# An audio tower with attention and a routed feed-forward: counts of expert pairs made on TensorE, squares on ScalarE

**Trace summary.** One profiled execution on the slowest core, in us unless ns is written; L12 is line 12 of the kernel. 1 busy time (PEld: TensorE's weight loads), 2 busy tenths in 40 slices (PEclk: granted clock), 3 DMA queues, 4 the chain that ended last, 5 costly groups with the idle time before them and its releaser, 6 DMA issues.

```text
span 411.5 us, 10989 instructions
## 1 busy us (share of the span) xinstructions
PE 334.1 (81%) x3465; PEld 278.7 (68%) x3465; DVE 281.7 (68%) x892; ACT 206.8 (50%) x582; POOL 201.3 (49%) x217
## 2 busy tenths in 40 slices
PE   0756998898879988630589999999999999999980
PEld 0354776576756856430259999999987888888970
DVE  5637456989898887659538878787856566556650
ACT  1243439465866854320057988887833333433420
POOL 7997500264835624648577777100027455730131
PEclk9965559559696585555599999999999999999996
DMA  6600000604321101102434454322234444543300
GB/s 175 215 0 1 3 1 2 205 23 122 99 61 30 32 19 35 41 21 50 136 105 138 134 163 138 125 79 106 80 140 167 158 161 153 172 149 127 134 21 12
DMA packets 26226, 38.41 MB, mean 93 GB/s; under 512 B 6934, under 2 KB 11910, under 8 KB 26172
## 3 DMA queue, kind: packets, MB, share of 16 engines
q1 hardware_dynamic: 19324, 27.90, 19.8%
q0 software_dynamic: 6848, 9.81, 9.0%
HBM read 11.57 MB, written 6.41 MB: 44 GB/s over the span
## 4 chain that ended last, share of the span: by engine, by line
PE 58%; DVE 22%; ACT 9%; issue 5%; DMA 1%; DVEq 1%; SPq 1%; POOLq 0%; ACTq 0%
PE ps_qk L1427 3%; PE ps_tok L1427 3%; DVE wg_sb L1134 3%; PE ps_qk L1428 3%; PE ps_tok L1428 3%; PE ps_sim L1447 3%; PE ps_qk L1429 3%; PE ps_sim L1446 3%; PE ps_sim L1448 3%; PE ps_norm L1447 3%; PE ps_tok L1429 3%; PE ps_norm L1446 3%; PE ps_norm L1448 3%; PE ps_tok L1327 2%; ACT wqkv_sb L796 2%
## 5 line engine op out<-in xcount | busy, mean ns | idle before, releaser
L588 POOL DMA_INDIRECT out<-row x47 | 46.2, 984 | 97.5 <-DVE row L1164 56.7
L554 POOL DMA_INDIRECT rows<-row,pos x48 | 64.2, 1338 | 49.3 <-DVE pos L1030 32.3
L796 ACT ACTIVATE wqkv_sb<-ps_tok 128x512 f16<-128x512 f32 x60 | 35.5, 597 | 44.4 <-PE ps_tok L1429 43.7
L796 ACT ACTIVATE wqkv_sb<-ps_qk 128x512 f16<-128x512 f32 x61 | 36.3, 597 | 34.3 <-PE ps_qk L1429 32.8
L565 POOL DMA_INDIRECT row<-rows,gidx x47 | 44.6, 948 | 17.1 <-issue 13.9
L1134 DVE SCALAR_TENSOR_TENSOR wg_sb<-ps_tok,wqkv_sb 128x512 f16<-128x512 f32 x60 | 39.3, 688 | 17.4 <-ACT wqkv_sb L796 9.6
L1134 DVE SCALAR_TENSOR_TENSOR wg_sb<-ps_qk,wqkv_sb 128x512 f16<-128x512 f32 x61 | 40.1, 688 | 12.5 <-PE ps_sim L1448 5.5
L1446 PE MATMUL ps_norm<-w2h,wqkv_sb 128*128 x244 | 44.4, 219 | 0.7 <-DVE wg_sb L1134 0.7
L1448 PE MATMUL ps_norm<-w2h,wg_sb 128*128 x244 | 44.4, 219 | 0.0
L1447 PE MATMUL ps_norm<-w2l,wqkv_sb 128*128 x244 | 44.4, 219 | 0.0
L1448 PE MATMUL ps_sim<-w2h,wg_sb 128*128 x240 | 43.8, 219 | 0.0
(11 more groups left out here) (284 smaller groups left out, 944.6 us busy)
## 6 DMA issues: line engine op xcount, KB each, us to landing
wraw<-w1s SPq DMA_DIRECT2D x75, 256.0 KB
wraw<-in_L_ffn_W SPq DMA_DIRECT2D x4, 512.0 KB, 7.8
w1row<-in_L_ffn_W SPq DMA_DIRECT2D x4, 512.0 KB, 8.7
wraw<-in_L_ffn_W SPq DMA_DIRECT2D x8, 256.0 KB, 4.6
wqkv_sb<-in_L_attn_w_qkv SPq DMA_DIRECT2D x1, 768.0 KB, 4.6
rows<-row,pos POOLq DMA_INDIRECT x48, 3.4
row<-rows,gidx POOLq DMA_INDIRECT x47
out<-row POOLq DMA_INDIRECT x47
```

Of the source, the lines that this page charges most:

```text
L554: pool.indirect_dma_start(rows, bass.IndirectOffsetOnAxis(ap=pos[:, b, j:j + 1], axis=0), row[0:TOK, NT * b + j, :], None).then_inc(sent, 16)
L588: pool.indirect_dma_start(out_rows, bass.IndirectOffsetOnAxis(ap=row[0:n, t, DEST:DEST + 1].bitcast(U32), axis=0), row[0:n, t, 0:D], None, ...
L796: act.activation(hhi[:, u % 3, at], HPS[u % 2][:, at], ACT.Relu).then_inc(h_high, 1)
```

**Timings so far.**

| what | value |
|---|---|
| time, median of 3 runs | 415.13 us (410.87 to 415.55) |
| the profiled execution's own time | 413.32 us |
| its span | 411.5 us |
| busy in the span: PE, DVE, ACT, POOL | 334.1, 281.7, 206.8, 201.3 us |
| busy from 120 to 140 us: PE, DVE, ACT | 19.00, 17.18, 14.88 of 20 us |
| chain, a step of the pipeline: `var` begins | at 101.55 us, in the next step at 118.11 us |
| in that step DVE holds the chain | from 108.12 to 119.31 us, ACT mostly before |
| one operation of `polish` on DVE (L891) / the exponential of `root` on ACT (L668) | 0.18 / 0.22 us |
| last batch, on the chain: bias added (L987) / shares written (L1020) / places written (L1030) | from 180.94 / until 185.64 / until 186.32 us |
| experts: first warming matmul on the chain (L1453) | 201.44 us |

**Computes.**

```python
# tokens: differences of x, embedding, smoothing in both directions, linear
h = _L0_tok_ref(x, ...)                       # (8, 750, 128)
# channel attention on layernorm(h), 8 heads of 64 channels
h = h + _L0_attn_ref(_layernorm(h), gamma, w_qkv, temperature, w_out)
# feed-forward on layernorm(h): 8 experts, each token uses its best 2
h = h + _L0_ffn_ref(_layernorm(h), Wr, br, W1, b1, W2, b2)

def _moe_forward(x, Wr, br, W1, b1, W2, b2):
    logits = xf @ Wr + br
    probs = jax.nn.softmax(logits, axis=-1)
    vals, idx = jax.lax.top_k(probs, K)                    # K = 2
    cw = (jax.nn.one_hot(idx, E) * vals[..., None]).sum(axis=1)
    for each expert e:
        h = relu(xf @ W1[e] + b1[e])
        acc = acc + cw[:, e, None] * (h @ W2[e] + b2[e])
```

**Patch.** The code of a pair (a, b) becomes (a + 64)(b + 64), made by one addition and one product. The pair counts of a batch, which VectorE summed from the mask and added to a running sum, are now made by TensorE in one partition of PSUM from the mask and the counts of the batch before, and VectorE copies them to `counts` in `place`. `rank` takes its offset from `counts`, which is fp32, in place of `msum`, which was bf16. The first squaring of `polish` is done on ScalarE at the end of `rho` and `rho2`. The factor 1/(WS*WS) of the shares is part of the product that writes them. The names of tiles that fall away or are added are left out below.

```diff
@@ -669,11 +672,13 @@
 
             def rho(b):
                 act.wait_ge(done["var"], b + 1)
-                root(kap[:, 3, :], kap[:, 2, :], UP_TOKEN).then_inc(done["rho"], 1)
+                step(act, root(kap[:, 3, :], kap[:, 2, :], UP_TOKEN))
+                act.activation(kap[:, 1, :], kap[:, 3, :], ACT.Square).then_inc(done["rho"], 1)
 
             def rho2_(b):
                 act.wait_ge(done["var2"], b + 1)
-                root(rho2[:, 2, :], rho2[:, 1, :], 0).then_inc(done["rho2"], 1)
+                step(act, root(rho2[:, 2, :], rho2[:, 1, :], 0))
+                act.activation(rho2[:, 0, :], rho2[:, 2, :], ACT.Square).then_inc(done["rho2"], 1)
 
             def roots(b):
                 act.wait_ge(done["clamp"], b + 1)
@@ -888,7 +893,6 @@
 
             def polish(y, square, t, out):
 
-                step(dve, dve.tensor_tensor(t, y, y, ALU.mult))
                 step(dve, dve.scalar_tensor_tensor(t, t, -0.5, square, ALU.mult, ALU.mult))
                 step(dve, dve.scalar_tensor_tensor(out, t, 1.5, y, ALU.add, ALU.mult))
 
@@ -993,14 +997,12 @@
                 for j in range(NT):
                     last = dve.max_index(topi[:, j, :], top[:, j, :], l[:, j, :])
                 step(dve, last)
-                step(dve, dve.tensor_copy(ids[:, :, :], topi[:, :, 0:2]))
-                dve.scalar_tensor_tensor(code[:, 0, :], ids[:, :, 0], 16.0, ids[:, :, 1], ALU.mult, ALU.mult)
-                step(dve, dve.tensor_tensor(code[:, 1, :], ids[:, :, 0], ids[:, :, 1], ALU.add))
-                step(dve, dve.tensor_tensor(code[:, 0, :], code[:, 0, :], code[:, 1, :], ALU.add))
-                dve.tensor_tensor(mask[:, b % 2], code[:, 0, :].rearrange("p (j k) -> p j k", k=1).to_broadcast((TOK, NT, NP)),
+                step(dve, dve.tensor_scalar(ids[:, :, :], topi[:, :, 0:2], CODE, None, ALU.add))
+                step(dve, dve.tensor_tensor(code[:, :], ids[:, :, 0], ids[:, :, 1], ALU.mult))
+                dve.tensor_tensor(mask[:, b % 2], code[:, :].rearrange("p (j k) -> p j k", k=1).to_broadcast((TOK, NT, NP)),
                                   pair_codes[0:TOK, :].rearrange("p (j e) -> p j e", j=1).to_broadcast((TOK, NT, NP)),
                                   ALU.is_equal).then_inc(done["top2"], 1)
-                every = exp_ids[0:TOK, :].rearrange("p (j e) -> p j e", j=1).to_broadcast((TOK, NT, E))
+                every = code_ids[0:TOK, :].rearrange("p (j e) -> p j e", j=1).to_broadcast((TOK, NT, E))
                 for c in range(2):
                     last = dve.tensor_tensor(oh[:, c], every, ids[:, :, c:c + 1].to_broadcast((TOK, NT, E)), ALU.is_equal)
                 step(dve, last)
@@ -1010,20 +1012,17 @@
 
                 dve.wait_ge(done["exp_logits"], b + 1)
                 step(dve, dve.tensor_reduce(sums[:, 0, :], exl[:, b % 2], AX, ALU.add))
-                dve.wait_ge(done["top2"], b + 1)
-                dve.tensor_reduce(mrow[:, :], mask[:, b % 2].rearrange("p j e -> p e j"), AX, ALU.add)
                 dve.wait_ge(chosen_ready, b + 1)
                 dve.tensor_tensor(chosen[:, b % 2], chosen[:, b % 2], exl[:, b % 2], ALU.mult)
-                step(dve, dve.tensor_scalar(sums[:, 0, :], sums[:, 0, :], WS * WS, None, ALU.mult))
-                dve.tensor_tensor(msum[:, b + 1, :], mrow[:, :], msum[:, b, :], ALU.add).then_inc(counted, 1)
                 step(dve, dve.reciprocal(sums[:, 1, :], sums[:, 0, :]))
-                dve.tensor_tensor(row[0:TOK, NT * b:NT * b + NT, CW:CW + E], chosen[:, b % 2],
-                                  sums[:, 1, :].rearrange("p (j k) -> p j k", k=1).to_broadcast((TOK, NT, E)),
-                                  ALU.mult).then_inc(done["shares"], 1)
+                dve.scalar_tensor_tensor(row[0:TOK, NT * b:NT * b + NT, CW:CW + E], chosen[:, b % 2], 1.0 / (WS * WS),
+                                         sums[:, 1, :].rearrange("p (j k) -> p j k", k=1).to_broadcast((TOK, NT, E)),
+                                         ALU.mult, ALU.mult).then_inc(done["shares"], 1)
 
             def place(b):
 
                 dve.wait_ge(done["rank"], b + 1)
+                dve.tensor_copy(counts[:, b, :], RUNNING).then_inc(counted, 1)
                 dve.tensor_tensor(rk[:, :, :], RANK, mask[:, b % 2], ALU.mult).then_inc(rank_read, 1)
                 dve.wait_ge(rank_read, b + 1)
                 step(dve, dve.tensor_reduce(posf[:, :], rk[:, :, :], AX, ALU.add))
@@ -1335,16 +1334,21 @@
                 bank_small("rank", b)
                 if b == 0:
                     pe.wait_ge(table_consts, TABLE_CONSTS)
+                for j in range(NT):
+                    pe.matmul(RUNNING, lhsT=onesb[0:TOK, 0:1], rhs=mask[:, b % 2, j, :], start=(j == 0),
+                              stop=(b == 0 and j == NT - 1))
+                if b:
+                    pe.matmul(RUNNING, lhsT=ones[0:1, 0:1], rhs=counts[:, b - 1, :], start=False, stop=True)
                 pe.matmul(RANK, lhsT=tri[0:TOK, 0:TOK], rhs=mask[:, b % 2], start=True, stop=False)
+                if b:
+                    pe.matmul(RANK, lhsT=ones[0:1, 0:TOK],
+                              rhs=counts[:, b - 1:b, :].to_broadcast((1, NT, NP)), start=False, stop=False)
                 for j in range(NT - 1):
                     pe.matmul(RANK[:, j + 1:NT, :], lhsT=onesb[0:TOK, 0:TOK],
                               rhs=mask[:, b % 2, j:j + 1, :].to_broadcast((TOK, NT - 1 - j, NP)), start=False, stop=False)
                 pe.matmul(RANK, lhsT=step_row[:, 0:TOK],
                           rhs=pair_base[:, :].rearrange("p (j e) -> p j e", j=1).to_broadcast((1, NT, NP)),
-                          start=False, stop=False)
-                pe.matmul(RANK, lhsT=onesb[0:TOK, 0:TOK],
-                          rhs=msum[:, b:b + 1, :].to_broadcast((TOK, NT, NP)), start=False,
-                          stop=True).then_inc(done["rank"], 1)
+                          start=False, stop=True).then_inc(done["rank"], 1)
 
             here = dict(rest=rest, tokens=tokens, gram=gram, turn=turn, qk=qk, norms=norms, sim=sim, union=union,
                         px=px, tokens2=tokens2, rank=rank)
@@ -1355,7 +1359,7 @@
 
             pe.wait_ge(counted, B)
             pe.wait_ge(rank_read, B)
-            pe.matmul(COUNT, lhsT=onesb[0:TOK, :], rhs=msum[:, B, :], start=True, stop=True).then_inc(counts_ps, 1)
+            pe.matmul(COUNT, lhsT=ones[0:1, :], rhs=counts[:, B - 1, :], start=True, stop=True).then_inc(counts_ps, 1)
             pe.wait_ge(done["norm2"], B)
             pe.wait_ge(done["copy_c"], B)
             pe.wait_ge(done["square"], B)
```

More of the change, by code:

```diff
@@ L77 @@
 WARM = 24
+CODE = 64
 SLOTW = 4
@@ L160, in audio_tower @@
         exp_ids = sb("exp_ids", [128, E])
+        code_ids = sb("code_ids", [128, E])
         pair_base = sb("pair_base", [1, NP], BF16)
@@ L205, in audio_tower @@
         ids = sb("ids", [TOK, NT, 2])
-        code = sb("code", [TOK, 2, NT])
+        code = sb("code", [TOK, NT])
         oh = sb("oh", [TOK, 2, NT, E])
@@ L210, in audio_tower @@
         mask = sb("mask", [TOK, 2, NT, NP], BF16)
-        msum = sb("msum", [TOK, B + 1, NP], BF16)
-        mrow = sb("mrow", [TOK, NP])
+        counts = sb("counts", [1, B, NP])
         sums = sb("sums", [TOK, 2, NT])
@@ L284, in audio_tower @@
         COUNT = ps_small[:, 384:384 + NP]
+        RUNNING = ps_small[0:1, 416:416 + NP]
         BEFORE = ps_tok2[0:NB, 1, 256:257]
@@ L468, in _ @@
             const(pool.memset(attn[:, :, :, :], 0.0))
-            const(pool.memset(msum[:, 0, :], 0.0))
             const(pool.memset(step_row[:, :], 1024.0))
@@ L477, in _ @@
                                base=0, pattern=[[1, 128]], channel_multiplier=-1))
+            const(pool.iota(code_ids[:, :], [[1, E]], base=CODE, channel_multiplier=0,
+                      allow_small_or_imprecise_dtypes=True))
             const(pool.iota(exp_ids[:, :], [[1, E]], base=0, channel_multiplier=0,
@@ L514, in _ @@
                 b, up = PAIRS[lo][1], 1 if a % 2 == 0 else -1
-                table_const(pool.iota(pair_codes[:, lo:lo + n], [[up * (16 * a + 1), n]], base=a + (16 * a + 1) * b,
+                table_const(pool.iota(pair_codes[:, lo:lo + n], [[up * (a + CODE), n]], base=(a + CODE) * (b + CODE),
                                       channel_multiplier=0, allow_small_or_imprecise_dtypes=True))
```

**After the run.** Change in run time: +1.7%.

The kernel after took 420.85 us in the median (418.79 to 421.87, 4 runs), the kernel before 413.0 us beside it (409.56 to 415.55, 4 runs): a ratio of 1.0173, 95% interval 1.0111 to 1.0235. The change made the kernel slower by 1.7%, where 413 us in a range from 408 to 417 was forecast. A ratio here is the one on record with its interval, not the quotient of the two medians; where a kernel's times scatter the two differ by up to 0.4%.

A forecast was written before the change was run, and what follows sets the result against it. The prediction took a VectorE-ScalarE chain to bound the pipeline until about 150 us, then TensorE to 180 us. A 2.5 us gain against 2 us back, summed as minus 0.5 to minus 3 us, gave 413 us, range 408 to 417.

The forecast's parts named there:

- The pipeline: Until about 150 us, VectorE and ScalarE take turns on the chain; expected gain 2.5 us from these steps.
- some five steps: Pipeline steps where VectorE sets the pace: 0.85 us net saved in each, 4 us at most.
- full TensorE slots: In the pipeline, TensorE nearly full in some steps; said to hide a part more of VectorE's saving, no separate size.
- The rival named in the prediction: Longer rank stage delays TensorE's queue 1 us in each of eight steps: 418 us; slower by over 2% had chance 0.05.
- The drain: From 150 to 180 us, chain through TensorE: rank matmuls cost 0.9 to 1.0 us in each of two batches, 2 us.
- fp32 matmul of 168 columns: In the rank stage, estimated at 0.63 us, replacing a bf16 matmul of 0.33.
- The six count matmuls: Small matmuls added to TensorE's work per batch, at 0.09 us each, adding 0.5 us.
- The last batch: VectorE saves 1.0 us between 180.9 and 186.3, but rank matmuls end no earlier than the old row write: no gain.
- The squares: Moved one for one, 0.2 us off VectorE, 0.22 onto ScalarE; 0.3 us a step comes back where ScalarE holds the chain.
- The experts: The expert stage, said to be untouched by the change.
- the most that was named: Largest pipeline saving, 4 us at most over some five steps, set against the 2 us cost from 150 to 180 us.

**Why the prediction was wrong.**

Shown cause: the counts moved to TensorE make each batch's rank stage longer, the matmuls that give each token its place, and TensorE's longer queue is paid for in nearly every batch.

With the counts on TensorE as the only change the kernel took 421.28 us against 412.4; with that part alone taken out of the changed kernel it took 415.64 us instead of 420.85. With the full work on TensorE and VectorE's old counting kept too, so with no relief at all, it took 420.05 us against 412.34. And with a smaller dose, dummy matmuls that nobody reads, it took 415.5 against 412.4.

Added up over the eight rank stages of the profiled executions, from the start of each to the start of TensorE's next work (to its end for the last), the dummies took 3.8 us more of TensorE than before, and the kernel lost 3.1; with the old counting kept it was 7.0 more and 7.7 lost; in the changed kernel 7.5 more and 7.9 lost. These sums hold the effect of the clock on the stages too. The new wait of a rank stage for the counts of the batch before is no cause that shows: in the changed kernel four of the eight stages started with no pause of TensorE ahead of them, two right behind the mask that they read, and two right behind ScalarE's copy out of the same bank, as before the change.

- **The pipeline was to gain 2.5 us. This step failed.** It took what VectorE saved as a gain in some five steps, and said that full TensorE slots would hide a part. From the second token matmuls of the first batch to those of the sixth, the kernel before took 84.4 us and the changed one 89.6: not 2.5 us less but some 5 more. From 100 to 140 us the chain of waits had lain on TensorE for about 13 of 40 us; in the changed kernel all of it did, with TensorE busy 40.00 of 40 us (34.64 before) and VectorE down to 29.83. On such a chain rank work is paid in every step, and the sum had charged it only in the drain, from about 150 us on, where the pipeline runs empty. The stages from 94 to 150 us took 1.67 to 2.16 us each, against 0.87 to 0.90. With the counts back on VectorE and TensorE still full, a step took 17.2 us; with them on TensorE, 18.5 to 18.6. A full TensorE is not the condition of the loss: with the counts moved as the only change it still paused for 1.6 of the 40 us. The rival named in the prediction, a rank stage that delays TensorE's queue by 1 us in each of eight batches, with 418 us, is the mechanism that happened; its time lay just outside the range, and 420.85 was measured.
- **TensorE's clock was left out.** Between 100 and 140 us the granted clock, a mean of the two levels 1.2 and 2.4 GHz, was 0.73 of full speed before and 0.59 in the changed kernel. At the higher level the six matmuls of `qk` took 1.47 us and the twelve records of the second token matmuls 1.67; at the lower they took 2.74 and 3.10. So the pauses that went did not come back as so much more work done: 232 matmuls in these 40 us, 236 before. That the clock fell because the pauses went was not shown, and how much of the loss is the clock's is not separated from the rest. The Trainium skill, in "TensorE: Matmul & The Clock Gate", section "What's actually happening", describes a clock gate with these two levels; the trace shows only those two.
- **The drain was to cost 2 us, 0.9 to 1.0 in each of two batches. Right in kind, too small per batch.** A rank stage took 1.14 us more. The fp32 matmul of 168 columns that adds the earlier counts was sized at 0.63 us, scaled from fp32 matmuls of 137 columns; it took 0.85. The five bf16 matmuls behind it took 0.65 us against 0.46, which nothing in the sum had. The six count matmuls were over-sized: 0.31 us, not 0.5. From the seventh batch's second token matmuls to the eighth's it took 12.81 us with the counts on VectorE, 13.35 with the dummies and 14.18 in the changed kernel. In the step before that only 0.2 us was lost (12.74 against 12.51 from start to start): before the change the chain had run there over VectorE's operations, some of which fell away; how much of the difference that is was not isolated.
- **The last batch was to gain nothing. It lost 1.1 us.** From the mask to the start of the write of the places it took 3.88 us (188.76 to 192.64), against 2.80 before (183.48 to 186.28). VectorE's own work got shorter there, but it then waited for the rank matmuls. From the second token matmuls of the sixth batch to that write it took 39.91 us after (152.73 to 192.64) and 37.39 before (148.89 to 186.28): the whole drain cost 2.5 us, near the 2 forecast, but only because a smaller loss in one step made up for this one. That nearness is luck.
- **The squares were called a swap, 0.2 us for 0.22.** Alone in the old kernel they cost more: 418.52 us against 412.34. Two steps of its profiled execution were 0.4 to 0.5 us longer and a third 3.2 us; why was not shown. Beside the counts on TensorE they cost nothing that shows: with the squares put back on VectorE the changed kernel still took 420.43 us. The parts don't add up. The 0.8% that stays when only the counts go back may be the squares, or the shorter VectorE stretch with the lower granted clock that came with it (0.63 against 0.70 from 80 to 140 us); no kernel left out both squares and counts together.
- **The experts, called untouched, were to within 1 us.** From the first warming matmul to the end of the span it is 210.1 us before (411.5 less 201.44) and 209.1 after (417.0 less 207.93).
- **The range was wider than its sum.** A gain of 2.5 us less a cost of 2 gives 0.5, and the most that was named, 4 less 2, gives 2; nothing named gives the 3 us at its end. And 413 us was forecast from 415.13, while the median of the kernel before, beside the changed one, was 413.0.

**What to carry to other kernels.**

In a pipeline over several engines, work moved from the engine that holds the chain goes to the queue of another: look at that one's pauses in the same stretch first, 5.4 us in 40 here, and at what clock it ran between them. A small fp32 matmul on a path that a stage waits for costs more than its columns: measure it together with the matmuls behind it. Put the wanted load in as dummy work before the change is written; here dummy matmuls of 0.53 us a batch in the drain already cost 3.1 us.

**What the runs showed of the hardware.**

- TensorE, busy without a pause by the trace from 100 to 140 us, was granted 0.59 of full speed in three kernels (the changed one, and the changed one with the counts or the squares put back), and 0.73 in the kernel before, where it paused for 5.4 us. Full speed is thus not what steady work got here.
- Five bf16 matmuls with 125x125 weights took 0.46 us behind a bf16 matmul or behind four small fp32 records and a bf16 one, and 0.65 us right behind the fp32 matmul with one row and 168 columns, all at the lower clock level.
- VectorE operations of 0.2 us took 2.0 and 2.24 us beside a 128x1024 fp32 addition on GpSimd in the kernel before (at 79.5 and 82.0 us); after the change other operations were hit (1.62 and 2.01 us, at 79.5 and 81.8), since they now fell beside it.
